# Another set of tiles for GpSimd's products with B in a selective scan, and the last product with C shared by two engines

### What is the reference?

```python
def step(state, xs):
    d_t, B_t, C_t, u_t = xs
    dA = jnp.exp(d_t[..., None] * A)
    state = state * dA + (d_t * u_t)[..., None] * B_t[:, None, :]
    y_t = jnp.einsum('ben,bn->be', state, C_t)
    return (state, y_t)
...
y = y + D[None, :, None] * u
y = y * jax.nn.silu(z)
...
x = x + jnp.tanh(g_xattn[0]) * ssm(ctx_1024, layernorm(x), ...)
x = x + jnp.tanh(g_ffn[0]) * bitlinear_ffn(layernorm(x), ...)
x = x + jnp.tanh(g_xattn[1]) * attention(layernorm(x), ctx_1024, ...)
x = x + jnp.tanh(g_ffn[1]) * mixture_of_experts(layernorm(x), ...)
```

### What was edited?

GpSimd makes the products with B of tiles 2, 6, ..., 26 (seven) where it made those of tiles 3, 7, ..., 31 (eight); VectorE makes the others. Of the last tile's product with C, VectorE makes the first 512 columns, behind its last scan, and GpSimd the other 512; a semaphore hc_last reports VectorE's half to TensorE and to the load of Wo.

```diff
@@ -49,7 +49,7 @@
 
 
 def by_pool(t):
-    return t % 4 == 3
+    return t % 4 == 2 and t < ST - 4
 
 
 def pool_tiles(t):
@@ -291,7 +291,7 @@
                      "pool_init ctx_split conv_w sel_ready conv_done u_done zstat zpow znb sz_done xproj_done "
                      "ld_dt wdt_mm wdt_evac bc_evac dpre_done dabs drelu dexp done_1p dln ddelta dhi_done dlo_done "
                      "wabs wsum_done iw_done wq_step wq_done nacol_done gate_done "
-                     "dbc_done ubc_done exp_done dbu_done ucopied dbu_pool scan_done hc_done nsum_done yevac yg_done yT_done x1_done "
+                     "dbc_done ubc_done exp_done dbu_done ucopied dbu_pool scan_done hc_done hc_last nsum_done yevac yg_done yT_done x1_done "
                      "fst fpow fnorm fxl fscale fq fqT_done fqT_evac mm1_done g1_done fact fpow2 fhq fT_done fT_evac mm2_done "
                      "x2_done prs prv_done G_done G_evac wk_split wqh wql "
                      "aln apow axn axT_done axTH axTL piece_done raw_done psq_done pnorm pT_done pT_evac "
@@ -326,7 +326,8 @@
             sp.dma_start(Wqr, d["Wq"]).then_inc(s["ld_wq"], 16)
             sp.wait_ge(s["dlo_done"], 12)
             sp.dma_start(Wkr, d["Wk"]).then_inc(s["ld_wk"], 16)
-            sp.wait_ge(s["hc_done"], ST + 1)
+            sp.wait_ge(s["hc_done"], ST)
+            sp.wait_ge(s["hc_last"], 1)
             sp.dma_start(Gf, d["Wo"]).then_inc(s["ld_wo"], 16)
             sp.wait_ge(s["yT_done"], 2 * B)
             sp.dma_start(stage[:, 4096:6144], d["WvT"]).then_inc(s["ld_wv"], 16)
@@ -400,12 +401,13 @@
             xproj(P, P, 6)
             def nsum(t):
                 et, jj = divmod(t, JT)
-                pe.wait_ge(s["hc_done"], t + 1)
+                if t < ST - 1:
+                    pe.wait_ge(s["hc_done"], t + 1)
                 if t == JT:
                     pe.wait_ge(s["yevac"], 1)
                 for hf in range(2):
                     if t == ST - 1:
-                        pe.wait_ge(s["hc_done"], t + 1 + hf)
+                        pe.wait_ge(*((s["hc_done"], ST) if hf else (s["hc_last"], 1)))
                     last = pe.matmul(ps[:, 6 + hf, :], nwin[:, P - CH - CH * jj:2 * P - CH - CH * jj],
                                      hC[t % HC][:, 512 * hf:512 * hf + 512], start=(jj == 0), stop=(jj == JT - 1))
                     if t == ST - 1 or hf == 1:
@@ -1026,6 +1028,11 @@
                     soft_delta(2)
                 if t == 20:
                     y_gate(0)
+            dve.wait_ge(s["scan_done"], ST)
+            dve.wait_ge(s["nsum_done"], ST - HC)
+            dve.wait_ge(s["bc_evac"], 2)
+            last = ST - 1
+            dve.tensor_tensor(hC[last % HC][:, 0:512], hb[last % HB][:, 0:512], Cs[:, 0:512], ALU.mult).then_inc(s["hc_last"], 1)
             dve.wait_ge(s["gate_done"], 1)
 
             def x1(b):
@@ -1354,9 +1361,8 @@
                 if t < ST - 1:
                     pool.tensor_tensor(hC[t % HC], hb[t % HB], Cs, ALU.mult).then_inc(s["hc_done"], 1)
                 else:
-                    for hf in range(2):
-                        c_ = slice(512 * hf, 512 * hf + 512)
-                        pool.tensor_tensor(hC[t % HC][:, c_], hb[t % HB][:, c_], Cs[:, c_], ALU.mult).then_inc(s["hc_done"], 1)
+                    pool.tensor_tensor(hC[t % HC][:, 512:1024], hb[t % HB][:, 512:1024], Cs[:, 512:1024], ALU.mult
+                                       ).then_inc(s["hc_done"], 1)
                 if t in (10, 13):
                     low_delta(4 + t // 13)
                 if t in (12, 15):
```

### Where does the old version spend its time?

The page is one execution under the profiler, slowest core; times in us unless marked ns, Lnnn a source line. Parts: engine busy times, 40 slices in busy tenths (PEclk is TensorE's granted clock), DMA queues, the critical chain, the costliest instruction groups (busy, mean ns, idle before and its releaser), DMA issues.

```text
span 696.3 us, 9082 instructions
## 1 busy us (share of the span) xinstructions
PE 611.0 (88%) x2900; PEld 457.0 (66%) x2900; DVE 502.6 (72%) x999; ACT 336.0 (48%) x642; POOL 394.0 (57%) x336
## 2 busy tenths in 40 slices
PE   5968776887467699989999899999999899999996
PEld 3534333443244488867878678788888667787785
DVE  4699988896977777868998689966876574344323
ACT  2863375534441754468444784355444553333331
POOL 1027799997126767867678676687855222222222
PEclk9967899999696999999999999999999999999999
DMA  9000000041300000000000000200000201110001
GB/s 318 20 1 0 0 0 1 7 174 52 130 0 1 0 1 1 2 0 2 1 1 0 1 1 1 92 0 1 1 1 0 67 24 46 46 47 24 1 0 61
DMA packets 8062, 19.66 MB, mean 28 GB/s; under 512 B 1416, under 2 KB 4872, under 8 KB 7248
## 3 DMA queue, kind: packets, MB, share of 16 engines
q1 hardware_dynamic: 7936, 18.73, 7.9%
q0 software_dynamic: 80, 0.36, 0.2%
HBM read 18.04 MB, written 1.05 MB: 27 GB/s over the span
## 4 chain that ended last, share of the span: by engine, by line
PE 46%; DVE 24%; issue 6%; ACT 3%; POOL 1%; POOLq 0%; DVEq 0%; ACTq 0%
PE ps L348 16%; PE ps L666 6%; PE ps L553 6%; PE ps L576 5%; PE ps L585 5%; DVE hs L1172 3%; PE ps L543 2%; PE ps L563 2%; DVE work L1022 2%; DVE rr L1148 2%; PE ps L652 1%; DVE stage L1166 1%; ACT work L830 1%; DVE stage L1164 1%; DVE G L1022 1%
## 5 line engine op out<-in xcount | busy, mean ns | idle before, releaser
L830 ACT ACTIVATE work<-ps,hs,rq 128x256 f32<-128x256 f32 x128 | 71.0, 559 | 101.2 <-DVE hs L1177 98.9
L1425 POOL TENSOR_TENSOR rK<-work,rK 128x512 fp32r<-128x512 f32 (+1 forms) x28 | 36.0, 1287 | 96.3 <-ACT rK L878 96.3
L348 PE MATMUL ps<-rA 128*128 128x512 f32 (+1 forms) x304 | 78.9, 393 | 1.1 <-DVE x L1193 1.1
L1394 POOL TENSOR_TENSOR work<-work 128x512 f32<-128x512 f32 x64 | 66.7, 1041 | 22.6 <-ACT work L823 22.0
L409 PE MATMUL ps<-work,nwin 128*128 128x512 f32 x128 | 66.8, 649 | 13.1 <-POOL work L1355 10.1
L1414 POOL TENSOR_TENSOR work<-work,hs 128x512 f32<-128x512 f32 x64 | 66.5, 1040 | 11.8 <-DVE hs L1182 11.8
L1172 DVE TENSOR_REDUCE hs<-ps 128x2 f32<-128x512 f32 x64 | 44.0, 688 | 38.7 <-PE ps L553 38.2
L1355 POOL TENSOR_TENSOR work<-work,bcz 128x1024 f32<-128x1024 f32 x21 | 51.5, 2460 | 34.8 <-DVE work L1022 34.7
L585 PE MATMUL ps<-G,work 128*128 128x256 f32 x256 | 67.1, 385 | 2.0 <-DVE work L1188 1.6
L553 PE MATMUL ps<-stage 128*128 128x256 f32 x256 | 66.4, 382 | 0.0
L576 PE MATMUL ps<-work,ctxn 128*128 128x256 f32 x256 | 66.4, 382 | 0.0
(11 more groups left out here) (220 smaller groups left out, 1385.5 us busy)
## 6 DMA issues: line engine op xcount, KB each, us to landing
bcz<-in_moe SPq DMA_DIRECT2D x14, 384.0 KB, 3.2
stage<-in_w SPq DMA_DIRECT2D x2, 1024.0 KB, 8.9
stage<-in_Wq SPq DMA_DIRECT2D x1, 2048.0 KB, 7.7
G<-in_Wo SPq DMA_DIRECT2D x1, 2048.0 KB, 8.8
x<-in_x SPq DMA_DIRECT2D x1, 1024.0 KB, 7.1
cstage<-in_Wk SPq DMA_DIRECT2D x1, 1024.0 KB, 9.8
stage<-in_WvT SPq DMA_DIRECT2D x1, 1024.0 KB, 4.8
out<-work SPq DMA_DIRECT2D x4, 256.0 KB, 2.2
```

Of the source, the lines that this page charges most:

```text
L348: last = pe.matmul(out, a, r, start=(n == 0), stop=(n == len(terms) - 1))
L830: act.activation(Pb[n % 4][:, qt, :], ps[:, n % 2, qt * S:qt * S + S], ACT.Exp, bias=hs[:, n % 4, 2 + qt:3 + qt], scale=rq[:, (n // GRP) % ...
L1394: pool.tensor_tensor(psq[p % 2], praw[p % 4], praw[p % 4], ALU.mult).then_inc(s["psq_done"], 1)
```

### How fast was the old version?

| | before |
|---|---|
| time, median of 3 (lowest to highest) | 697.12 us (695.99 to 697.93) |
| time of the profiled execution | 698.05 us |
| span of its profile | 696.3 us |
| TensorE busy | 611.0 us (88%) |
| VectorE busy | 502.6 us (72%) |
| ScalarE busy | 336.0 us (48%) |
| GpSimd busy | 394.0 us (57%) |

### What did the forecast say?

The prediction took GpSimd's queue to set the end of the stage; relieving it gains about 1.2 us, the one-tile shift elsewhere sums to near zero, giving 696.0 us, between 693.8 and 698.8.

### What happened to the run time?

The edit cost 1.2% of the run time.

The change makes the kernel 1.2% slower: 705.94 us median (705.41 to 707.00) against 697.52 us (695.99 to 699.34) measured beside it, a ratio of 1.0122 (95% interval 1.0093 to 1.0150). The span of the profiled execution goes from 696.3 to 703.8 us.

The account below looks back on a forecast made before the run.

Parts of the forecast that it names:

- The step that failed: Tiles before the end: shifting GpSimd's products with B by one tile brings gains and losses up to 2 us, sum near zero.
- The way to the other side: Middle: tiles 14 and 18 products hit GpSimd's fullest stretch, scan 18 waits some 3 us more; 699.5 us; slower given 0.13.
- the end: Last tiles: tile 31's product with B moves to VectorE, TensorE's last eight matmuls start about 1.2 us earlier.
- Halving the last product: Last tile's product with C: sharing it adds little, being done on both engines while TensorE still sums tile 30.
- the end's gain reaches the finish of the kernel: After the stage: what follows is one chain, so about 1.2 us should reach the end.

### Why was the prediction wrong?

**The step that failed** is the sentence that moving GpSimd's products with B by one tile only brings gains and losses that sum to near zero; the prediction gave no price for any place where they meet other work. I predicted 696.0 us (693.8 to 698.8) and 0.13 for slower; the kernel took 705.94 us against 697.52 us, 8.4 us more. The shift by one tile alone, with the old end, took 704.01 us against 698.03 us, 6.0 us more. The changed end alone (tile 31's product with B moved to VectorE, the last product with C halved) took 697.71 us against the same 698.03 us. So the main cause of the slowdown is the shift of GpSimd's products with B by one tile, against side work that stayed at its fixed tiles. Side work is what else stands in the engines' queues between the tiles: the softplus that makes delta for the last sixteen tiles, GpSimd's 64-row products low_delta and low_du, and the read-out of the first sixteen tiles' sums from PSUM. With all of it moved one tile earlier too, the changed kernel took 697.93 us against 698.03 us.

**What the shift collides with** is two things, and the runs price both.
- The softplus products on VectorE. They read two SBUF operands, and in the traces they end 1.1 us after the GpSimd instruction that was running. The shift made them start earlier in such an instruction, and two of them took 2.82 and 3.35 us in place of 1.57 and 2.21 us. That is 2.4 of the 3.5 us by which VectorE was behind at scan 11. Another 0.8 us are waits: in this stretch its scans waited 1.5 us for ScalarE's exponentials, which came late behind the softplus, where VectorE had waited 0.70 us for TensorE before. With the softplus alone moved a tile earlier, on ScalarE and VectorE, VectorE was 1.3 us ahead at scan 11, and the kernel took 700.39 us against 697.15 us.
- The read-out of the first sixteen tiles' sums. It sits on VectorE behind scan 18, and scan 18 now waits 2.55 us for GpSimd's own product; before, the wait for GpSimd was scan 19's, behind the read-out. TensorE, which needs the read-out before it can go on summing, stood idle 6.54 us in place of 3.00 us, and 2.9 us more were lost by scan 23. With the read-out and the gating behind it alone moved a tile earlier, ahead of scan 18, this loss went and the kernel took 701.78 us against 697.15 us.

**The way to the other side**, the prediction's own case for a slower kernel, had the right start: GpSimd's product for tile 18 would make scan 18 wait some 3 us (2.55 us measured). It was priced at 699.5 us (some 3 us onto 696.0 us make about 699), 6.4 us too low. It left out the softplus, and that the read-out which TensorE needs stands just behind scan 18 in VectorE's queue.

**What held** is the end. Taking tile 31's product from GpSimd and giving it to VectorE was to bring about 1.2 us; from scan 23 to VectorE's first read-out of the last sums the end brings 1.2 us in the changed kernel and in the one with the changed end alone. Halving the last product adds little, as said: the two halves take 0.77 and 1.72 us and TensorE's eight matmuls still take 3.70 us. No run had the halving by itself.

**That the end's gain reaches the finish of the kernel isn't shown.** The changed end alone was 0.15% faster, with an interval from 0.35% faster to 0.04% slower. In single profiled executions the rest of the span after the last sums varies by some 4 us from kernel to kernel, though no instruction of it differs. In the changed kernel this rest was 3.3 us longer than in the kernel before. The largest piece is one group of twelve matmuls at the start of the experts (the mixture of experts, the last block), which starts behind a gap. The chain of waits of the kernel before:

```profile
556.00 3.00 PE ps L348 x12
```

and of the changed kernel:

```profile
561.44 4.57 PE ps L349 x12
```

The view by windows (us, TensorE busy, granted clock, DMA share, GB/s), the gap and what follows it, first of the kernel before:

```profile
553.00:556.00 3.00, 1.38 (x7) 1.00 0.83 258
556.00:560.00 4.00, 4.00 (x16) 1.00 0.01 3
```

then of the changed kernel:

```profile
558.40:561.40 3.00, 1.42 (x6) 1.00 0.79 259
561.40:565.40 4.00, 3.96 (x11) 0.57 0.01 2
```

The gap is alike, but in the changed kernel TensorE's granted clock falls to a mean of 0.57 of full speed behind it, that is for most of the four us to the lower of its two levels (1.2 and 2.4 GHz), and in the kernel before it doesn't. This costs 1.57 of the 3.3 us; about 1.0 us more goes in the same way some 70 us after the stage, where the mean granted clock over 4.5 us was 0.50 against 0.62. The kernels with the shift alone, with all side work moved and with the softplus moved took 3.0 us for these twelve matmuls, the other three 4.6 us; with all side work moved the rest was 3.0 us longer all the same, so that this group is not the whole of it.

The kernel before shows such a spread by itself: six of its executions with a mean granted clock of 0.950 took 698.87 to 700.61 us, and six with 0.961 to 0.963 took 694.93 to 695.41 us. The changed kernel's four had 0.945 to 0.950; the one at 0.950 took 705.41 us, 4.8 to 6.5 us more than the kernel before at that clock. So the 2.4 us of the slowdown that the shift alone doesn't show go along with the clock, at least in part; whether the changed kernel brings the lower clock about or met it by chance stays open.

### What carries over to other kernels?

When work is dealt out to engines by index, other work pinned to fixed indices belongs to the pattern: shift one and the other must go with it, or each place where they meet has to be priced. Look above all for an instruction in one engine's queue that a third engine waits for; a wait of 2.55 us ahead of the read-out took TensorE's idle time there from 3.00 to 6.54 us. And a product of two SBUF operands on VectorE beside a busy GpSimd has no fixed price: 1.5 to 3.4 us here, by where in GpSimd's instruction it starts.

### What did the runs show of the hardware that was not expected?

Beside GpSimd, VectorE's 128x1024 softplus products of two SBUF operands ended 1.07 to 1.10 us after the end of the GpSimd instruction that was running, whether they took 1.50 or 3.35 us in all, and the GpSimd product that was issued meanwhile took about 3.34 us in place of 2.36. TensorE's granted clock either stayed at 1.00 or fell to a mean of 0.57 behind gaps of the same length and the same busy time (1.38 and 1.42 of 3.00 us), with 1.57 us between the two outcomes for the twelve matmuls behind the gap.
